# Latent attention, chunk preparation: the next chunk's transposes and token parts placed inside the current chunk

### Which function is being tuned?

```
h  = layernorm(x) * (1 + cb) + sb                # x: 2 x 2048 x 256
nx = h * rsqrt(mean(h*h) + 1e-6) * g1
Q  = (nx @ Wq.T).reshape(B, S, 4, 64)
Kc = nx @ Wkc.T                                  # one 64-wide key for all heads
Vc = nx @ Wvc.T                                  # one 64-wide value for all heads
attn = softmax(Q Kc' / 8)                        # over all 2048 tokens
X  = h + (attn @ Vc).reshape(B, S, 256) @ Wo.T
```

### What was edited?

The token parts get a second home: chunks with an even number use `nxT`, chunks with an odd number a part of `pT`. The next chunk's transposes are issued on PE behind the K product of the current chunk, the token copies on ACT and subtractions on DVE behind those of K; the first chunk's are made in `begin`. K's product moves from `b_t[0]` to `b_y`, the V products from `b_t[1]` and `b_o` to `b_o` and `b_y`, so that `b_t` serves the transposes alone; the second V product waits for K's subtraction (`need("klo", 1)`). On DVE `tokens` of the next chunk moves from between the Q subtractions to the head of `prep`; `mean_square` (DVE) and `root_mean` (ACT) of the chunk after next move from the head of the following `prep` to the end of this one, behind `normalise` and `squares`.

```
+        def token_parts(g, s):
+            if g % 2 == 0:
+                return nxT[s]
+            return pT[s][:, 0:KD * CH // (2 * P), :, :].rearrange("p a h n -> p (a h n)").rearrange("p (k n) -> p k n", k=KD)
...
         ACT
                     if i == 3:
                         squares(0)
                         root_mean(0)
+                        tokens_hi(0)
...
                 squares(1)
+                root_mean(1)
+
+            def tokens_hi(g):
+                for k in range(KD):
+                    act.wait_ge(S["nT"], START + g * KD + k + 1)
+                    nc.scalar.copy(token_parts(g, 0)[:, k, :], b_t[k][:]).then_inc(S["nhi"], 1)
 
             def prep(need, b, c):
                 g = b * NC + c + 1
-                if g < NG:
-                    root_mean(g)
-                for k in range(KD):
-                    need("nT", k + 1)
-                    nc.scalar.copy(nxT[0][:, k, :], b_t[k][:]).then_inc(S["nhi"], 1)
                 for h in range(H2):
...
                 need("kp", 1)
-                nc.scalar.copy(kk[0][:, bass.ds(c * CH, CH)], b_t[0][:]).then_inc(S["khi"], 1)
+                nc.scalar.copy(kk[0][:, bass.ds(c * CH, CH)], b_y[:]).then_inc(S["khi"], 1)
+                if g < NG:
+                    tokens_hi(g)
                 for j in range(2):
...
                 if g + 1 < NG:
                     squares(g + 1)
+                    root_mean(g + 1)
...
         DVE
                         tokens(0)
                         normalise(1)
+                        tokens_lo(0)
+                        mean_square(1)
...
+            def tokens_lo(g):
+                for k in range(KD):
+                    dve.wait_ge(S["nhi"], START + g * KD + k + 1)
+                    lo(token_parts(g, 1)[:, k, :], b_t[k][:], token_parts(g, 0)[:, k, :]).then_inc(S["nlo"], 1)
 
             def prep(need, b, c):
                 g = b * NC + c + 1
                 if g < NG:
-                    mean_square(g)
-                for k in range(KD):
-                    need("nhi", k + 1)
-                    lo(nxT[1][:, k, :], b_t[k][:], nxT[0][:, k, :]).then_inc(S["nlo"], 1)
+                    need("nT", KD, apart=True)
+                    tokens(g)
                 if g == NC - 1:
                     last_moments()
...
                 for h in range(H2):
-                    if h == 2 and g < NG:
-                        need("nT", KD, apart=True)
-                        tokens(g)
                     need("qhi", h + 1)
...
                 need("khi", 1)
...
+                if g < NG:
+                    tokens_lo(g)
                 for j in range(2):
...
                 if g + 1 < NG:
                     normalise(g + 1)
+                    mean_square(g + 1)
...
         PE
-            def prep(need, b, c):
-                if b == 0 and c == 0:
-                    pe.wait_ge(L["id"], 2)
-                need("olo", 0)
-                need("tlo", 0)
-                need("vlo", 0)
-                need("klo", 0)
+            def token_transposes(g):
+                pe.wait_ge(S["nx"], START + (g + 1) * CT)
+                if g:
+                    pe.wait_ge(S["nlo"], START + g * KD)
                 for k in range(KD):
-                    need("nx", CT)
                     for t in range(CT):
                         x = nc.tensor.transpose(b_t[k][:, P * t:P * t + P], xa[:, t, P * k:P * k + P], ident[:])
                     x.then_inc(S["nT"], 1)
+
+            def prep(need, b, c):
+                g = b * NC + c
+                if g == 0:
+                    pe.wait_ge(L["id"], 2)
+                    token_transposes(0)
                 need("nlo", KD)
...
                 for h in range(H2):
-                    product(b_s[:, h, :], lambda a, k: wq[a][:, k, h, :], lambda e, k: nxT[e][:, k, :]).then_inc(S["qp"], 1)
-                product(b_t[0][:], lambda a, k: wk[a][:, k, :], lambda e, k: nxT[e][:, k, :]).then_inc(S["kp"], 1)
+                    product(b_s[:, h, :], lambda a, k: wq[a][:, k, h, :], of).then_inc(S["qp"], 1)
+                need("vlo", 0)
+                need("res", 0)
+                product(b_y[:], lambda a, k: wk[a][:, k, :], of).then_inc(S["kp"], 1)
+                need("tlo", 0)
+                if g + 1 < NG:
+                    token_transposes(g + 1)
+                need("olo", 0)
                 for j in range(2):
+                    if j == 1:
+                        need("klo", 1)
                     for i in range(2):
...
```

More of the change, by code:

```diff
@@ L1078, in prep @@
                     nc.scalar.copy(v_st[:, bass.ds(c * CT + 2 * j, 2), 0:DH],
-                                   (b_t[1], b_o)[j][:].rearrange("p (t n) -> p t n", t=2)[:, :, 0:DH]).then_inc(S["vhi"], 1)
+                                   (b_o, b_y)[j][:].rearrange("p (t n) -> p t n", t=2)[:, :, 0:DH]).then_inc(S["vhi"], 1)
                 if g + 1 < NG:
                     squares(g + 1)
+                    root_mean(g + 1)
             def t_hi(need, m, h, j):
@@ L1240, in prep @@
                 need("khi", 1)
-                lo(kk[1][:, bass.ds(c * CH, CH)], b_t[0][:], kk[0][:, bass.ds(c * CH, CH)]).then_inc(S["klo"], 1)
+                lo(kk[1][:, bass.ds(c * CH, CH)], b_y[:], kk[0][:, bass.ds(c * CH, CH)]).then_inc(S["klo"], 1)
+                if g < NG:
+                    tokens_lo(g)
                 for j in range(2):
                     need("vhi", j + 1)
-                    lo(v_st[:, bass.ds(c * CT + 2 * j, 2), DH:P], (b_t[1], b_o)[j][:].rearrange("p (t n) -> p t n", t=2)[:, :, 0:DH],
+                    lo(v_st[:, bass.ds(c * CT + 2 * j, 2), DH:P], (b_o, b_y)[j][:].rearrange("p (t n) -> p t n", t=2)[:, :, 0:DH],
                        v_st[:, bass.ds(c * CT + 2 * j, 2), 0:DH]).then_inc(S["vlo"], 1)
@@ L1353, in prep @@
                 need("qlo", 0)
+                of = lambda s, k: token_parts(g, s)[:, k, :]
                 for h in range(H2):
-                    product(b_s[:, h, :], lambda a, k: wq[a][:, k, h, :], lambda e, k: nxT[e][:, k, :]).then_inc(S["qp"], 1)
-                product(b_t[0][:], lambda a, k: wk[a][:, k, :], lambda e, k: nxT[e][:, k, :]).then_inc(S["kp"], 1)
+                    product(b_s[:, h, :], lambda a, k: wq[a][:, k, h, :], of).then_inc(S["qp"], 1)
[6 more added lines that the diff above has]
+                need("olo", 0)
                 for j in range(2):
+                    if j == 1:
+                        need("klo", 1)
                     for i in range(2):
@@ L1361, in prep @@
                             for k in range(KD):
-                                x = nc.tensor.matmul((b_t[1], b_o)[j][:, D * i:D * i + D], nxT[a][:, k, P * t:P * t + P],
+                                x = nc.tensor.matmul((b_o, b_y)[j][:, D * i:D * i + D], of(a, k)[:, P * t:P * t + P],
                                                      wv[e][:, k, :], start=(i == 0 and n == 0 and k == 0),
```

### Where does the old version spend its time?

One profiled execution on the slowest core, in us unless ns is written; L12 is line 12 of the kernel. 1 busy time (PEld: TensorE's weight loads), 2 busy tenths in 40 slices (PEclk: granted clock), 3 DMA queues, 4 the chain that ended last, 5 costly groups with the idle time before them and its releaser, 6 DMA issues. The chain is left out here.

```text
span 2367.7 us, 48690 instructions
## 1 busy us (share of the span) xinstructions
PE 2058.1 (87%) x13983; PEld 1786.5 (75%) x13983; DVE 1670.8 (71%) x4189; ACT 1466.2 (62%) x3617; POOL 871.5 (37%) x1569
## 2 busy tenths in 40 slices
PE   2899999988989998369999998699999978689997
PEld 1677777777777777258889897588888867578776
DVE  3577676767767676468888886588888866544658
ACT  2666676766757665237888875378888853345442
POOL 2242333334333332005454552044454434450505
PEclk7899999999999999589999999899999985889999
DMA  3100000000010000700000000000000012143635
GB/s 120 28 15 15 24 21 16 22 19 18 19 32 14 14 15 10 265 28 1 0 0 0 0 0 0 1 1 0 0 0 0 0 47 81 65 163 110 188 103 158
DMA packets 66377, 95.42 MB, mean 40 GB/s; under 512 B 7472, under 2 KB 56496, under 8 KB 66096
## 3 DMA queue, kind: packets, MB, share of 16 engines
q1 hardware_dynamic: 60080, 76.97, 10.2%
q0 software_dynamic: 6144, 16.79, 2.2%
HBM read 51.00 MB, written 38.54 MB: 38 GB/s over the span
## 5 line engine op out<-in xcount | busy, mean ns | idle before, releaser
L398 POOL TENSOR_SCALAR wa_prob<-wa_prob,wa_rinv 128x192 f32<-128x192 f32 x512 | 243.4, 492 | 545.6 <-DVE wa_rinv L567 545.6
L1087 ACT CAST la_pThi<-la_b_t 128x512 fp32r<-128x512 f32 x512 | 293.0, 588 | 141.0 <-PE la_b_t L1387 133.2
L1158 DVE TENSOR_TENSOR la_pTlo<-la_b_t,la_pThi 128x512 fp32r<-128x512 f32 x512 | 341.5, 684 | 42.8 <-ACT la_pThi L1087 40.2
L1031 POOL TENSOR_SCALAR la_prob<-la_prob,la_rinv,la_level 128x1024 f32<-128x1024 f32 x256 | 306.0, 1207 | 78.3 <-DVE la_rinv L1264 78.3
L1255 DVE TENSOR_REDUCE la_nmax<-la_b_s 128x1 f32<-128x1024 f32 x256 | 311.2, 1217 | 24.1 <-PE la_b_s L1376 24.1
L1387 PE MATMUL la_b_t<-la_ident,la_prob 128*128 128x128 f32 x2048 | 303.5, 277 | 11.2 <-DVE la_pTlo L1158 4.7
L1100 ACT ACTIVATE la_prob<-la_b_s,la_nmax 128x1024 f32<-128x1024 f32 x256 | 288.4, 1127 | 7.1 <-DVE la_nmax L1255 5.2
L1387 PEld LDWEIGHTS la_b_t<-la_ident,la_prob 128*128 128x128 f32 x2048 | 235.5, 141 | 62.5 <-DVE la_pTlo L1158 35.5
L1396 PE MATMUL la_b_o<-la_pThi,la_v_st 128*128 128x256 f32 x1024 | 268.8, 296 | 0.0
L1396 PE MATMUL la_b_o<-la_pTlo,la_v_st 128*128 128x256 f32 x1024 | 253.3, 281 | 0.0
L1376 PE MATMUL la_b_s<-la_khi,la_q_now 128*128 128x512 f32 x512 | 221.2, 432 | 12.6 <-ACT la_prob L1100 12.6
(11 more groups left out here) (293 smaller groups left out, 5451.5 us busy)
## 6 DMA issues: line engine op xcount, KB each, us to landing
x_sorted<-la_zeros SPq DMA_DIRECT2D x10, 1024.0 KB
ex_arena<-x_sorted SPq DMA_DIRECT2D x80, 128.0 KB, 2.4
y_sorted<-ex_arena SPq DMA_DIRECT2D x80, 128.0 KB
ex_arena<-in_experts SPq DMA_DIRECT2D x9, 768.0 KB, 4.2
wa_xa<-in_x SPq DMA_DIRECT2D x8, 512.0 KB, 5.1
wa_v_st<-wa_v_st SPq DMA_DIRECT2D x16, 256.0 KB, 3.0
wa_xr<-in_x SPq DMA_DIRECT2D x8, 512.0 KB, 3.9
x_scratch<-wa_xr SPq DMA_DIRECT2D x8, 512.0 KB, 2.7
```

What stands on the lines that cost most here:

```text
L398: x = nc.gpsimd.tensor_scalar(p, p, rinv[:, r, hd:hd + 1], 1.0, ALU.mult, ALU.mult)
L1031: nc.gpsimd.tensor_scalar(p, p, rinv[:, h:h + 1], level[:, h, j:j + 1], ALU.mult, ALU.mult).then_inc(S["pn"], 1)
L1087: nc.scalar.copy(pT[0][:, 4 * j:4 * j + 4, h % 2, :], b_t[j % 2][:].rearrange("p (k n) -> p k n", k=4)).then_inc(S["thi"], 1)
L1158: return nc.vector.tensor_tensor(out, psum, hi.bitcast(F32), ALU.subtract)
```

### What were the times without the change?

| | us |
|---|---|
| median of 3 runs (2365.36 to 2372.26) | 2371.08 |
| the profiled execution | 2369.41 |
| its span, first to last instruction | 2367.7 |

### What was expected?

No engine is full; a chain sets the preparation's period, with PE's Q waiting for DVE's low token parts. Savings of 17.3 (batch 0) and 20.0 (batch 1) take 2369.4 to 2332.1, a median of 2334; range 2327 to 2344.

### What happened to the run time?

New time over old: 0.9848, so faster.

| | before | after |
|---|---|---|
| median, us | 2368.89 (4 runs, 2365.36 to 2372.26) | 2333.5 (4 runs, 2330.5 to 2338.08) |
| the profiled execution, us | 2369.41 | 2333.72 |
| its span, us | 2367.7 | 2332.0 |
| mean granted clock | 0.929 | 0.938 |

The ratio of the times is 0.9848, 95% interval [0.9834, 0.9862]: 35 us faster, against a forecast of 2334.

The account below looks back on a forecast made before the run.

Parts of the forecast that it names:

- The chain: Latent attention preparation: DVE's own order, from one V's last subtraction to the next, sets the period, 12.92 us a chunk.
- Batch 0: First preparation: first scores at 1037.7 in place of 1056.46, 18.7 us saved, net 17.3 after the first tile.
- third, with the moments: Batch 0's third chunk: eight moment instructions, 1.7 us, now lie in DVE's chain between tokens and Q subtractions.
- first tile's loss: Batch 0's first tile: the mean square now stands between normalise and the first maximum and waits for ACT, 1.4 us.
- Batch 1: Second preparation: Q starts behind the output projection at 1461.0, first scores at 1508.8 against 1528.83, 20.0 us saved.
- The table load: Batch 1's second chunk: ACT loads its table inside the chain, 1.28 us, a period of 14.2; no added drain.
- Cost (b): PE's clock at new stalls of 1.0 to 2.7 us: between nothing and 2.73 us a chunk, taken as nothing.
- The row that the forecast leaned on: Before the last chunk of the earlier kernel: 3.5 us with only transposes in them left the clock at 1.00.
- The rival in which the clock falls in each chunk: Half of every chunk at 1.2 GHz makes PE the bound, 2.6 us more in six chunks: 2349, chance 0.08.
- the slowest case: Clock never rises: PE at 1.2 GHz throughout, some 20.2 us a chunk, slower than before: 2384, chance 0.04.
- Cost (a): Matmuls reading moving token parts out of the probability store: taken as 0, bounds -0.1 and +0.5 us a chunk.
- The sum: Net 17.3 in batch 0 plus 20.0 in batch 1: 37.3 us off the profiled execution of 2369.4.

Follow-up runs that it names:

- tokens back, filled: Changed kernel with the next chunk's tokens between the second and third Q subtraction on DVE, plus eight unused matmuls ahead of the transposes in five chunks: 2335.88, ratio 0.9859.

### Why the prediction came out right, step by step

**The chain.** 12.92 us a chunk was forecast from start-to-start differences of an execution in which these pieces never stood in this order; 996.48 to 1009.40 is 12.92. That the hundredths agree is luck: the four Q subtractions took 2.55 us (2.68 forecast), K's subtraction and the hop 0.74 (0.8), and the second V product to V's last subtraction 2.02 (1.85), and these cancel. On PE the transposes start 8.18 behind Q and the second V 11.40 (8.2 and 11.55 forecast). The runs with another order on DVE confirm what sets the period.

**Batch 0.**

| | forecast | measured |
|---|---|---|
| first Q | 983.7 | 983.09 (the stage starts 0.6 earlier) |
| first chunk | 13.5 | 13.39 |
| second | 12.92 | 12.92 |
| third, with the moments | 14.6 | 15.02 |
| last, to the first scores | 13.0 | 13.15 |
| first tile's loss | 1.4 | 9.98 - 8.61 = 1.37 |

**Batch 1.** From the first Q (1461.0 forecast) to the first scores, 47.8 forecast. TensorE's timeline after:

```profile
1444.77 0.63 PE L1349 MATMUL la_b_s<-la_nxThi,la_wqhi 128*128 128x512 f32 x2
...
1464.51 1.06 PE L1359 MATMUL la_b_t<-la_ident,la_xa 128*128 128x128 f32 x8 [2.09 <-issue]
...
1492.22 0.39 PE L1403 MATMUL la_b_s<-la_khi,la_q_now 128*128 128x512 f32 x1
```

1492.22 - 1444.77 = 47.45, where the earlier trace rows give 1528.83 - 1460.98 = 67.85: 20.40 saved, 20.0 forecast. Its chunks took 10.49, 13.99, 12.89 and 10.08; the forecast had 10.76, 14.2, 12.92 and 9.92.

**The table load.** Forecast: 1.28 us inside the chain and nothing more. ScalarE's timeline after:

```profile
1460.39 1.28 ACT L1055 ACT_TABLE_LOAD   x1
1461.69 0.21 ACT L1055 ACTIVATE la_rrms<-la_ms 128x4 f32<-128x4 f32 x1
```

The root begins 1.30 after the load, and the chunk is 13.99 - 12.92 = 1.07 longer. The drain that the Trainium skill adds ("ScalarE: Activation LUTs", What ACT_TABLE_LOAD costs) does not show here either; by it the chunk would have come out at some 15.4, an estimate from the page's figure.

**Where a step failed.** Cost (b), the clock at the new stalls, was taken as nothing. A busy window of the kernel after, behind the stall of 2.35 in the third chunk:

```profile
1023.20:1026.80 3.60, 3.60 (x14) 3.12 (x13) 2.38 (x8) 0.27 (x1) 0.00 (x0) 0.53 0.00 0
```

The clock does fall there, in one of the five chunks that have such stalls; the stall is longer than its neighbour's by 2.35 - 0.73 = 1.62, about the 1.7 of the moments that stand in this turn of DVE's chain. The price is small: the third chunk is 0.4 over its forecast and the next one 0.15. Nor does the clock fall there each time. Five traces have this stall, at 2.35 to 2.39 us, and in one of them, with the root left at its batch's head, the clock stays at 1.00:

```profile
1023.25 0.51 PE L1395 MATMUL la_b_y<-la_wvhi,la_nxThi 128*128 128x256 f32 x2 [2.38 <-DVE la_klo L1172]
```

```profile
1023.20:1024.70 1.50, 1.45 (x12) 1.45 (x13) 1.39 (x4) 0.00 (x0) 0.00 (x0) 1.00 0.00 0
```

The row that the forecast leaned on, the pause ahead of the last chunk of before with only transposes in it, was a poor guide: in the experiment with the tokens put back, stalls of 2.83 to 3.89 ahead of the transposes slow these in all five chunks that have one (1.15 to 1.94 us in place of 1.06), and the clock costs some 9 us in the median. The forecast held because stalls of about 1 us left the clock at 1.00 in every chunk of these traces, not because stalls are free. The rival in which the clock falls in each chunk is what the profiled execution of the same kernel does with `tokens` a few instructions later. Its price was added up wrongly, too: half of 10.76 us at half the clock makes 16.1 and not 15.5, which puts that rival at some 2353. In the slowest case 20.2 us a chunk, without transposes in the last, put batch 1 some 11 us late and not 4. Neither enters the sum of the forecast.

**Cost (a),** reading token parts out of the probability store: a pair of Q products takes 996.95 - 996.48 = 0.47 from `pT` and 1009.86 - 1009.40 = 0.46 from `nxT`. Over the fourteen pairs from the first Q pair to the last of K it is (1003.01 - 996.48) / 14 = 0.466 against (1015.81 - 1009.40) / 14 = 0.458, so about 0.13 us in a chunk's fifteen pairs, near the zero that was taken.

**The sum.** Forecast 37.3 off the profiled execution, measured 2367.7 - 2332.0 = 35.7. By stages of the two traces: the start 0.6, batch 0's preparation from the first reciprocal to the first scores 79.65 - 61.37 = 18.3, its first tile -1.4, batch 1's preparation 20.4; that is 37.9. The rest is work that the change doesn't touch: batch 0's other tiles -1.3, and everything from batch 1's first scores on -0.9. These are single executions, and spells of half clock in the tiles lie differently in each (one stands between 1432.9 and 1439.6 after); whether that is chance or follows from the change was not settled, and 2.2 us are less than two runs of one kernel differ.

### What carries over to other kernels?

Where no engine is full, add up the loop's chain start to start in the *new* order of each engine's queue, and see which engine's order closes it: here that gave the period to a tenth of a microsecond, and moving one step within DVE's queue gave 7.6 us more without touching any work. When a wait on TensorE goes, count it twice, once for itself and once for the clock behind it, and look at the longest wait that is left: here stalls of about 1 us left the clock up, and those of 1.9 us and more often did not. A second home for a buffer pays what its single home adds to the loop's period, here 1.67 us, and not the whole wait that stands there, 2.16.

### What did the runs show of the hardware?

- **Stalls and the granted clock.** Idle PE of 2.35 us ahead of V products (after, third chunk) and of 2.83 ahead of transposes (tokens put back) was followed by a clock near 0.50, and 1.91 and 2.02 (tokens back, filled) by slower transposes. Idle PE of 2.38 ahead of V products (root left at the batch's head), of 2.09 with the transposes behind it (after, batch 1) and a pause of 3.5 with transposes within it left it at 1.00. So the length of the pause alone does not decide in these runs; what else does stays open. The Trainium skill ("TensorE: Matmul & The Clock Gate", Part 4, PE-mode transpose) says that a transpose doesn't count as PE work as matmuls do. The experiment with the tokens put back is in keeping with that but no test of it, since behind a stall of 2.83 us the clock was at 0.50 for all the transposes; the pause of the earlier trace rows speaks against it.
- **Work without use can pay.** Sixteen matmuls a chunk, put in a wait, made the kernel before 12.1 us faster (0.9945 [0.9932, 0.9957]), and eight gave back some 9 us of the median in the experiment with the tokens put back.
